# Two row scatters of GpSimd parted, each behind a signal of TensorE, in a gated cross-attention and mixture-of-experts layer

### Which function is being tuned?

```python
# attention: 16 heads of 8; keys and values are both ctx, the query is layernorm(x)
energy = einsum('nqhd,nkhd->nhqk', q, k)
attn = softmax(energy / sqrt(128), axis=3)
x = x + tanh(g_xattn) * (einsum('nhql,nlhd->nqhd', attn, v).reshape(...) @ w_out.T + b_out)
# experts: 8 of them, two for each row of layernorm(x), at most C rows each
logits = xt @ Wg                      # first and second choice by argmax
p1 = cumsum(mask1) - mask1            # place of a row in its expert's list
p2 = cumsum(mask2) - mask2 + sum(mask1)
xe[idx1, pos1] += xt * keep1; xe[idx2, pos2] += xt * keep2
ye = gelu(xe @ W1 + b1) @ W2 + b2     # 128 -> 512 -> 128
x = x + tanh(g_ffn) * (ye[idx1, pos1] * w1 * keep1 + ye[idx2, pos2] * w2 * keep2)
```

### What does the change do?

The two scatters of a step are issued apart. The first keeps its place at the head of GpSimd's step, and now also waits for `qkT_psum` of this step's `a`. The second moves behind L438 and the two copies of L447, and ahead of L451, L455 and L458, and waits for `cum_ready` of this step's `k`.

```diff
+            def scatter_rows(d, i):
+                nc.gpsimd.indirect_dma_start(
+                    xs_dram, bass.IndirectOffsetOnAxis(ap=slot_i[:, d % NX, i:i + 1], axis=0),
+                    xrow[:, d % NX, i, :], None).then_inc(row_out[d % NX], 16)
+
             def step(t, n, x, a, m, b, p, q, c, w, r, k, d):
                 if d is not None:
                     pool.wait_ge(slot_done, at(d, 1, 1))
                     pool.wait_ge(ids_done, at(d, 1, 1))
                     pool.wait_ge(xn2_ready, at(d, 1, 1))
-                    for i in range(2):
-                        nc.gpsimd.indirect_dma_start(
-                            xs_dram, bass.IndirectOffsetOnAxis(ap=slot_i[:, d % NX, i:i + 1], axis=0),
-                            xrow[:, d % NX, i, :], None).then_inc(row_out[d % NX], 16)
+                    wait(pool, qkT_psum, gone(t + 1, A_AT))
+                    scatter_rows(d, 0)
                 if b is not None:
...
                     last.then_inc(values_ready, 1)
+                if d is not None:
+                    wait(pool, cum_ready, gone(t + 1, K_AT))
+                    scatter_rows(d, 1)
                 if n is not None:
                     pool.wait_ge(ln1_var, at(n, 1, 1))
```

### What did one profiled run look like?

The page is one execution under the profiler, slowest core; times in us unless marked ns, Lnnn a source line. Parts: engine busy times, 40 slices in busy tenths (PEclk is TensorE's granted clock), DMA queues, the critical chain, the costliest instruction groups (busy, mean ns, idle before and its releaser), DMA issues.

```text
span 416.8 us, 13745 instructions
## 1 busy us (share of the span) xinstructions
PE 314.3 (75%) x3993; PEld 255.5 (61%) x3994; DVE 273.1 (66%) x1084; ACT 220.2 (53%) x656; POOL 220.8 (53%) x367
## 2 busy tenths in 40 slices
PE   1689987877878877878752079999999999999300
PEld 1356655545545545555441079999999998999300
DVE  4758987787787887876467425555555555555286
ACT  2478866665576566665430135555555555555131
POOL 2413366756656656656667105555555554555352
PEclk9999999999999999999995569999999999999755
DMA  7933321212212110000001212222222222221196
GB/s 204 304 113 108 114 90 65 78 40 77 76 43 80 61 57 29 21 28 29 25 29 47 71 44 64 64 64 63 63 64 65 63 67 56 61 60 56 55 355 197
DMA packets 40157, 33.85 MB, mean 81 GB/s; under 512 B 4998, under 2 KB 32936, under 8 KB 40112
## 3 DMA queue, kind: packets, MB, share of 16 engines
q1 hardware_dynamic: 35216, 24.58, 20.2%
q0 software_dynamic: 4320, 8.43, 6.3%
q10 hardware_dynamic: 576, 0.26, 0.3%
HBM read 17.95 MB, written 15.77 MB: 81 GB/s over the span
## 4 chain that ended last, share of the span: by engine, by line
PE 39%; issue 26%; ACT 13%; DVE 5%; DMA 4%; SPq 2%; another core or an unknown queue 1%; DVEq 1%; POOL 0%; ACTq 0%; POOLq 0%
PE main_scores L704 15%; PE main_scores L690 15%; ACT qT L520 5%; ACT probs L527 5%; PE max_scores L681 2%; DVE x_all L913 2%; DVE x_all L917 2%; PE main_scores L623 1%; DMA choice_rows<-y_s,dest 1%; PE mixed L598 1%; ACT oS L532 1%; DMA yc<-choice_rows 1%; ACT xn2T L512 1%; DMA expert_rows<-pad 1%
## 5 line engine op out<-in xcount | busy, mean ns | idle before, releaser
L474 POOL DMA_INDIRECT choice_rows<-y_s,dest x71 | 78.8, 1109 | 81.6 <-DVE y_s L894 46.5
L545 ACT ACTIVATE hT<-main_scores,ex_cur 128x128 f32<-128x128 f32 x284 | 81.2, 369 | 70.5 <-PE main_scores L690 69.7
L772 DVE TENSOR_REDUCE negmax<-max_scores 128x8 bf16<-128x1024 f32 x64 | 77.9, 1217 | 32.6 <-remote 21.7
L527 ACT ACTIVATE probs<-main_scores 128x1024 f32<-128x1024 f32 x64 | 62.0, 1021 | 45.7 <-issue 43.2
L690 PE MATMUL main_scores<-xtT,ex_cur 128*128 128x128 f32 x568 | 78.5, 282 | 1.5 <-DVE xtT L886 1.5
L704 PE MATMUL main_scores<-w_sb,hT 128*128 x568 | 79.2, 283 | 0.4 <-ACT hT L545 0.4
L431 POOL DMA_INDIRECT expert_rows<-xrow,slot_i x64 | 64.2, 1003 | 16.8 <-issue 16.1
L690 PEld LDWEIGHTS main_scores<-xtT,ex_cur 128*128 128x128 f32 x568 | 70.6, 195 | 3.3 <-DVE xtT L886 1.9
L704 PEld LDWEIGHTS main_scores<-w_sb,hT 128*128 128x128 f32 x568 | 69.6, 193 | 1.7 <-issue 0.6
L884 DVE COPY ex_cur<-ex_sb 128x644 f32 x71 | 35.3, 497 | 49.4 <-issue 35.4
L458 POOL TENSOR_TENSOR rstd<-ve,neg_half 128x1 f32<-128x1 f32 x32 | 17.7, 554 | 53.2 <-DVE ve L757 52.9
(11 more groups left out here) (132 smaller groups left out, 473.2 us busy)
## 6 DMA issues: line engine op xcount, KB each, us to landing
xt<-expert_rows SPq DMA_DIRECT2D x71, 64.5 KB
choice_rows<-zeros SPq DMA_DIRECT2D x16, 256.0 KB
yc<-choice_rows SPq DMA_DIRECT2D x16, 256.0 KB, 5.4
ex_sb<-in_L_ffn_W_dram SPq DMA_DIRECT2D x4, 512.0 KB, 4.7
w_sb<-in_L_ffn_W_dram SPq DMA_DIRECT2D x4, 512.0 KB, 4.4
out_dram<-x_all SPq DMA_DIRECT2D x8, 256.0 KB, 3.8
x_all<-in_x_dram SPq DMA_DIRECT2D x5, 384.0 KB, 6.2
ctx_all<-in_ctx_dram SPq DMA_DIRECT2D x5, 384.0 KB, 6.2
```

Of the source, the lines that this page charges most:

```text
L474: nc.gpsimd.indirect_dma_start(y_dram, bass.IndirectOffsetOnAxis(ap=dest[:, v, :], axis=0), y_s[:, v, :], None, bounds_check=last_row, oob ...
L527: nc.scalar.activation(probs[:, b % 2, 2 * g:2 * g + 2, :].rearrange("p g k -> p (g k)"), E_ALL[:, 1024 * g:1024 * g + 1024], ACT.Exp, sca ...
L545: last = nc.scalar.activation(hT[:, v % 2, c, :], H_BANK[v % 2][:, c * P:c * P + P], ACT.Gelu, bias=ex_cur[:, v, FF + D + c:FF + D + c + 1])
L772: V.tensor_reduce(negmax[:, m % 3, 2 * h:2 * h + 2, 0:J], S_ALL[:, :].rearrange("p (g j k) -> p g j k", g=2, j=J), AX.X, ALU.max, negate=T ...
```

### How long did it take before?

| | |
|---|---|
| median of 3 runs | 418.43 us (417.49 to 420.23) |
| the profiled execution's own time | 418.9 us |
| its span | 416.8 us |
| TensorE busy / weight loads | 314.3 us (75%) / 255.5 us (61%) |
| VectorE busy | 273.1 us (66%) |
| ScalarE busy | 220.2 us (53%) |
| GpSimd busy | 220.8 us (53%) |
| mean granted TensorE clock | 0.932 |

### What happened to the run time?

Faster: a run takes 3.3% less time than it did.

| | before | changed |
|---|---|---|
| median | 419.33 us (417.49 to 420.49, 4 runs) | 405.06 us (404.47 to 405.86, 4 runs) |
| ratio, fast runs | | 0.9665 (0.962 to 0.9709) |
| span of the profiled execution | 416.8 us | 403.2 us |

Faster by 3.4%. In the changed kernel the lines behind the edit have moved: L431 is L427, L438 is L442, L447 is L451, L451 is L458, L458 is L465, and from ScalarE on every line is 7 higher (L527 is L534, L532 is L539, L772 is L779).

What follows compares the result with a forecast made beforehand. The prediction took the chain L628, held signal, `probs`, `oS`, L598, `mT` to bound each step. New step 3.19 + 1.56 + 1.06 = 5.81 us against 6.32, times 24, gains 12.2: 406.7 us (406.2 beside the runs), range 391 to 421.

Steps and rivals of the forecast that it cites:

- What bounds the kernel: Attention loop: while a scatter is worked on, finished signals of TensorE's narrow matmuls don't get out; `probs` starts 1.67 us late.
- How long one holds: A lone scatter was taken to hold signals 1.56 us from its start; upper bound 2.17, from a first of a pair.
- First scatter at 0.40, `probs` at 1.96: Times after `mT`: gated by `qkT_psum`, the first scatter lets signals out at 1.96, so `probs` starts then, not at 3.45.
- Second scatter at 3.19, `oS` at 4.75, step 5.81: Gated by `cum_ready`, the second scatter starts at 3.19, holds `o_ready` 1.56 us, and `oS` to `mT` takes 1.06.
- the sum: Step 5.81 us in place of 6.32, 0.51 x 24 steps, a gain of 12.2 us.
- What is queued behind the second wait: GpSimd's L451, L455, L458 and next scatter: L451 moves from 3.64 to 4.24, but the 0.6 us is covered.
- The loop's end: Where `a` and `b` run out, the second gate can delay: priced at nothing, at most 0.7 us, four times.
- What would show it: Signs: idle before `probs` from 1.6 to about 0.2 us a step, new idle before `oS` some 0.8, step 5.8.
- A: Rival: a lone scatter holds 2.17 us, as the first of a pair; step 6.42, 421 us, no change; chance 0.13.
- B: Rival: `o_ready` isn't held, so `oS` starts at 3.97 and DVE binds at 5.2 us a step; 392 us; chance 0.17.
- C: Rival: each parted scatter holds as long as the pair does now, 2.92 us; step 7.6, 449 us; chance 0.10.
- D: Rival: the change does nothing to the hold, its cause lying elsewhere; 418.9 us, no change; chance 0.05.

### Why was the prediction right, and where not?

- **What bounds the kernel.** Right: with no scatter the lag is gone (0.08 us), with one it ends 1.43 behind its start, with two it is the old one. "Narrow signals" was too narrow a name for what is held: it is the completion of narrow matmuls and with it each signal of TensorE behind them. It also lasts longer than "while a scatter is being worked on": to about 0.4 us behind its end.
- **How long one holds.** 1.56 was taken, 1.43 to 1.55 measured in six kernels. The row of a second scatter was the right one to take; that of a first held some of the next one's work, as feared.
- **First scatter at 0.40, `probs` at 1.96.** Missed: 0.93 and 2.41. The 0.29 us from releaser to start came from a scatter that carried its wait; this one has its wait ahead of it. It cost nothing, because `oS` is bound by the second scatter; with the wait written first they came at 0.40 and 1.86, and the time stayed.
- **Second scatter at 3.19, `oS` at 4.75, step 5.81.** 3.18 and about 4.67 in most steps; the mean step is 5.74. The hold was 0.07 shorter than taken, which over 24 steps is 1.7 of the 1.8 us by which the gain (14.0) exceeds the sum (12.2).
- **What is queued behind the second wait.** Right to price it at nothing: `rstd1` (now L458) started 4.27 after `mT`, as worked out (4.24), and neither maximum waits for GpSimd.
- **The loop's end.** Priced at nothing; everything behind the 25th `mT` together grew by 0.8 us, not taken apart.
- **What would show it.** The idle time before `probs` fell to 0.62 us a step and not to 0.2, with the first scatter's late start. The idle time before `oS` came, 0.40 in place of 0.8, since `probs` ended later; its releaser is given as L671, not unknown.
- **The rivals.** A fell with the run of one scatter. B fell: `oS` lies 0.79 behind L671's end. C fell with the length of a hold. D fell with the runs of none, one and two scatters. The rule of the Trainium skill that stood behind it ("SBUF — State Buffer", SBUF: two separate sides) has not fallen with it: it is about access to SBUF, and L628 starts 1.34 after `mT` without scatters and 1.35 with them. What comes late is TensorE's signals, and to conclude from that rule that they can't was a step of the prediction that it doesn't bear. The second gate leaves the hold in the path; without gates the same parting gives nearly twice the gain, a case that the prediction didn't weigh.

### What carries over to other kernels?

When a reader starts late though its writer's rows have ended, and the profile names no cause, look when the semaphore between them changed, and compare the same step with and without each other thing that runs in it; here one stage that begins ten steps late gave the comparison for free. An indirect DMA of GpSimd beside row- or column-tiled matmuls delays what TensorE signals until about 1.5 us behind its start, so put it where no such signal is due within that time, and not two back to back. A gate is a place, not a remedy: work out where it puts the instruction before keeping it, and try the version without it.

### What did the runs show that was not expected?

The indirect form holds past its own end and the plain form doesn't, from the same engine and with the same rows. And in the changed kernel some of VectorE's normalisations grew, by its timeline in the step of above:

```profile
111.72 0.77 DVE L793 TENSOR_SCALAR xn<-x_all,mv,rstd 128x128 f32<-128x128 f32 x1
...
112.44 0.69 DVE L802 TENSOR_SCALAR xrow<-x_all,mv,rstd 128x256 f32<-128x256 f32 x1
```

`xrow` took 0.40 to 0.42 us in the kernel before between 60 and 180 us; here the median of 23 is 0.69. `xn` took 0.34 in all steps there, and 0.34 to 0.79 here. L793 ends at 112.49, with the scatter that ends at 112.46. The Trainium skill ("SBUF — State Buffer", Who interferes with whom) says that a VectorE instruction which uses both port pairs and one of GpSimd exclude each other, and that the later one blocks until the first is done. The row of L793 agrees with that, but one of the kernel before doesn't: there the same instruction

```profile
118.80 0.34 DVE L786 TENSOR_SCALAR xn<-x_all,mv,rstd 128x128 f32<-128x128 f32 x1
```

starts 0.82 us into the first scatter of the earlier trace rows, which runs for 0.23 more, and isn't stretched. L802 has only 0.02 us of the scatter beside it and stretches all the same. What decides it stays open; VectorE had the slack.
